# Two adjacency transfers ahead of x, with their degree sums taken while x is under way

## The edit

The queue carries transfers 0 and 1 of the adjacency, then x, then the rest. VectorE adds transfers 0 and 1 before it begins with x. TensorE no longer waits for the weights at its start, and takes the degrees of transfers 2 to 5 before it waits for h. In block 0 the added transfers become 0 and 1 in the place of 5, so TensorE has six direct ones where it had seven.

```diff
--- before.py
+++ after.py
@@ -13,7 +13,7 @@
 X_CHUNKS = (8, 8, 16, 16, 16)
 
 
-ADDED = tuple((0, k) for k in (5, 6, 7, 9, 10, 12, 13, 14, 15)) \
+ADDED = tuple((0, k) for k in (0, 1, 6, 7, 9, 10, 12, 13, 14, 15)) \
     + tuple((1, k) for k in (0, 1, 2, 4, 5, 6)) \
     + tuple((2, k) for k in (0, 1, 2)) \
     + tuple((3, k) for k in (0, 1, 2, 3, 4, 5))
@@ -21,7 +21,7 @@
 
 
 DEGREES = (
-    [((0, k), "load", k, 0, 4) for k in (0, 1, 2, 3, 4, 8, 11)] + [((1, 1), "sum", 15, 0, 4)],
+    [((0, 0), "load", k, 0, 4) for k in (2, 3, 4, 5)] + [((0, k), "load", k, 0, 4) for k in (8, 11)] + [((1, 1), "sum", 15, 0, 4)],
     [((1, 3), "load", 3, 0, 8), ((1, 7), "sum", 6, 0, 8), ((1, 7), "load", 7, 0, 8)],
     [((2, 3), "sum", 2, 0, 16), ((2, 3), "load", 3, 0, 16)],
     [((3, 1), "load", 0, 12, 16), ((3, 4), "sum", 2, 7, 12), ((3, 6), "load", 6, 0, 4),
@@ -56,6 +56,8 @@
     at = [[i for i, load in enumerate(loads) if load[0] == b] for b in range(BLOCKS)]
     SLOT = max(tiles * WIDTHS[b] for b, _, tiles in loads)
     SLOTS = 12
+    X_BEHIND = 2
+    SUMS_FIRST = 4
     all_added = [at[b][k] for b, k in ADDED]
     added = [[i for i in all_added if loads[i][0] == b] for b in range(BLOCKS)]
     turn_after = [at[b][k] for b, k in TURN_AFTER]
@@ -155,9 +157,10 @@
 
         @block.sync
         def _(sp):
-            sp.dma_start(x_sb[:, :], x[:, :]).then_inc(x_landed, 16)
             before = 0
             for i in range(len(loads)):
+                if i == X_BEHIND:
+                    sp.dma_start(x_sb[:, :], x[:, :]).then_inc(x_landed, 16)
                 if i >= SLOTS:
 
                     sp.wait_ge(loads_used, i - SLOTS + 1)
@@ -332,6 +335,8 @@
                 nc.vector.scalar_tensor_tensor(result[:, cols], tmp[:, cols], 0.0, x_sb[:, cols], ALU.max,
                                                ALU.add).then_inc(finished, 1)
 
+            for i in range(X_BEHIND):
+                add_up(i)
             centre(0)
             centre(1)
             variance(0)
@@ -344,7 +349,7 @@
                 normalise(c)
 
             for i in range(len(loads)):
-                if i in all_added:
+                if i in all_added and i >= X_BEHIND:
                     add_up(i)
                 for b in range(LAST):
                     if i == finish_after[b]:
@@ -397,6 +402,8 @@
                 last.then_inc(deg_ready, 1)
 
             def project(b):
+                if b == 0:
+                    pe.wait_ge(w_landed, 16)
                 if b < LAST:
                     pe.wait_ge(agg_copied, b + 1)
                 else:
@@ -422,7 +429,9 @@
                 last.then_inc(root_made, 1)
 
             pe.wait_ge(consts_ready, CONSTS)
-            pe.wait_ge(w_landed, 16)
+            for _, source, k, tile, upto in DEGREES[0][:SUMS_FIRST]:
+                pe.wait_ge(*landed(k))
+                degrees(0, source, k, tile, upto)
             normalised = 0
             for i, (b, first, tiles) in enumerate(loads):
                 while normalised < XCH and X_FROM[normalised] < first + tiles:
@@ -430,7 +439,7 @@
                     pe.wait_ge(h_ready, normalised)
                     if X_FROM[normalised - 1] == 0:
                         turn_own_h()
-                here = [(e, step) for e in range(BLOCKS) for step in DEGREES[e] if at[step[0][0]][step[0][1]] == i]
+                here = [(e, step) for e in range(BLOCKS) for step in DEGREES[e][SUMS_FIRST * (e == 0):] if at[step[0][0]][step[0][1]] == i]
                 for e, (_, source, k, tile, upto) in here:
                     if source == "sum":
                         degrees(e, source, k, tile, upto)
```

## What the kernel has to compute

```
# x (8192, 64) f32, adj (8192, 8192) f32 of zeros and ones, W (64, 128) f32
h    = maximum(layernorm(x), 0)
deg  = sum(adj, axis=1, keepdims=True)
nb   = adj @ h / maximum(deg, 1)
out  = x + relu(concatenate([h, nb], axis=1) @ W.T)
```

## Where the time went without the edit

| what | before |
|---|---|
| time, median of 3 runs (lowest to highest) | 121.79 us (121.71 to 122.0) |
| the profiled execution's own time | 122.16 us |
| its span on the slowest core (all cores) | 120.2 us (117.8 to 120.2) |
| TensorE busy with matmuls | 84.7 us, 70% |
| VectorE busy | 70.4 us, 59% |
| ScalarE busy | 12.1 us, 10% |
| DMA: mean rate over the span | 300 GB/s |
| largest share of the chain that ended last | DMA of the adjacency, 46% |

### Its profile

One profiled execution on the slowest core, in us unless ns is written; L12 is line 12 of the kernel. 1 busy time (PEld: TensorE's weight loads), 2 busy tenths in 40 slices (PEclk: granted clock), 3 DMA queues, 4 the chain that ended last, 5 costly groups with the idle time before them and its releaser, 6 DMA issues.

```text
span 120.2 us, 1836 instructions; the slowest of 8 cores (117.8 to 120.2 us)
## 1 busy us (share of the span) xinstructions
PE 84.7 (70%) x786; PEld 42.6 (35%) x786; DVE 70.4 (59%) x94; ACT 12.1 (10%) x23; POOL 1.3 (1%) x13
## 2 busy tenths in 40 slices
PE   0000004999999999785746949986879948997991
PEld 0000003224223323121102417643438846986750
DVE  0000858968869689999985257667700593069502
ACT  4000281030120320000000210000011000100000
POOL 4000000000000000000000000000000000000000
PEclk9999999999999999999999999999999999999998
DMA  3999999999999999999999999999999999999200
GB/s 87 258 287 259 311 346 319 324 341 338 352 335 338 341 352 322 343 341 363 330 346 346 338 343 338 335 349 327 343 333 354 316 327 315 317 286 319 77 0 11
DMA packets 6343, 36.09 MB, mean 300 GB/s; under 512 B 960, under 2 KB 1728, under 8 KB 2496
## 3 DMA queue, kind: packets, MB, share of 16 engines
q1 hardware_dynamic: 6192, 35.92, 90.4%
q10 hardware_dynamic: 144, 0.07, 0.3%
HBM read 35.72 MB, written 0.26 MB: 299 GB/s over the span
## 4 chain that ended last, share of the span: by engine, by line
DMA 55%; DVE 23%; PE 12%; ACT 4%; issue 3%; SPq 0%; DVEq 0%
DMA ring<-adj 46%; DMA x_sb<-x 10%; PE agg L366 7%; DVE h L260 4%; DVE neg_mean L258 4%; DVE var L268 4%; DVE h L280 3%; ACT sq L203 3%; PE quarters L383 3%; DVE acc L301 2%; PE proj L406 1%; PE deg L395 1%; DVE rstd L275 1%; ACT std L208 1%; DVE corr L278 1%
## 5 line engine op out<-in xcount | busy, mean ns | idle before, releaser
L366 PE MATMUL agg<-ring,h 128*64 128x128 f32 (+2 forms) x512 | 62.3, 387 | 10.9 <-DMA ring<-adj 10.7
L366 PEld LDWEIGHTS agg<-ring,h 128*64 128x64 f32 x512 | 31.2, 137 | 43.1 <-issue 21.8
L301 DVE TENSOR_TENSOR acc<-acc,ring 128x2048 f32<-128x2048 f32 (+4 forms) x16 | 31.5, 1967 | 5.0 <-DMA ring<-adj 4.0
L301 DVE TENSOR_TENSOR acc<-ring 128x2048 f32<-128x2048 f32 (+1 forms) x4 | 8.6, 2157 | 17.5 <-DMA ring<-adj 17.5
L383 PE MATMUL quarters<-ring,ones 128*32 128x128 f32 (+2 forms) x150 | 13.8, 447 | 1.7 <-DMA ring<-adj 1.7
L412 PE MATMUL h_tr<-ident,h 128*128 128x128 f32 x4 | 1.1, 427 | 19.6 <-DVE h L280 19.6
L258 DVE TENSOR_REDUCE neg_mean<-x_sb 128x16 f32<-128x1024 f32 (+1 forms) x5 | 5.0, 999 | 12.4 <-DMA x_sb<-x 12.4
L231 ACT COPY quarters_sb<-quarters 128x128 f32<-128x128 f32 (+2 forms) x4 | 1.5, 373 | 67.4 <-PE quarters L383 67.4
L412 PEld LDWEIGHTS h_tr<-ident,h 128*128 128x128 f32 x4 | 0.7, 216 | 19.6 <-issue 19.6
L203 ACT ACTIVATE sq<-h 128x1024 f32<-128x1024 f32 (+1 forms) x5 | 4.4, 886 | 26.1 <-DVE h L260 26.1
L268 DVE TENSOR_REDUCE var<-sq 128x16 f32<-128x1024 f32 (+1 forms) x5 | 5.0, 1003 | 3.4 <-ACT sq L203 3.4
(11 more groups left out here) (31 smaller groups left out, 20.0 us busy)
## 6 DMA issues: line engine op xcount, KB each, us to landing
ring<-adj SPq DMA_DIRECT2D x29, 1024.0 KB, 28.4
x_sb<-x SPq DMA_DIRECT2D x1, 2048.0 KB, 11.6
ring<-adj SPq DMA_DIRECT2D x1, 768.0 KB, 34.1
ring<-adj SPq DMA_DIRECT2D x1, 576.0 KB, 33.1
ring<-adj SPq DMA_DIRECT2D x2, 256.0 KB, 23.7
ring<-adj SPq DMA_DIRECT2D x1, 448.0 KB, 31.2
ring<-adj SPq DMA_DIRECT2D x1, 320.0 KB, 30.3
ring<-adj SPq DMA_DIRECT2D x2, 128.0 KB, 15.9
```

The source lines that it names most:

```text
L301: nc.vector.tensor_tensor(acc[b][:, 0:width(i)], so_far, loaded(i), ALU.add).then_inc(loads_added, upto - counted[0])
L366: last = nc.tensor.matmul(agg[b][half * D:(half + 1) * D, 0:W], h[:, tile * D:(tile + 1) * D], loaded(i)[:, t * W:(t + 1) * W], start=(til ...
```

## Timing with the edit

Slower: a run takes 1.4% more time than it did.

| what | before | after |
|---|---|---|
| time, median of 4 runs each | 121.9 us | 123.01 us |
| ratio, with its 95% interval | | 1.014 (1.0093 to 1.0188) |
| the profiled execution's own time | 122.16 us | 123.39 us |
| its span on the slowest core (all cores) | 120.2 us (117.8 to 120.2) | 121.5 us (118.8 to 121.5) |
| TensorE / VectorE busy | 84.7 / 70.4 us | 85.7 / 72.7 us |

The changed kernel is slower: by 1.4% in the ratio, whose interval is 1.0093 to 1.0188. The ratio is not the quotient of the two medians, which lie 0.9% apart; by either figure the sign is clear, and the size is not known closer than that interval. The page after has these lines on clock, DMA and rate, in 40 slices of 3.04 us.

The account below looks back on a forecast made before the run. The prediction took the stream of transfers to bound the kernel and put the sum on the path that sets the end at 0, so it forecast an unchanged 121.9 us, between 121.3 and 122.7 us.

Parts of the forecast that it names:

- The stream of transfers is not touched: Transfer queue: no byte leaves the stream, and about 12 us of queued work remains, so the end moves by 0.
- x lands 6.4 us later, and the work on h ends 6.4 us later: VectorE's start: x behind 2.1 MB lands near 18.7 us, not 12.35 us; h ends near 51.9 us, not 45.53 us.
- The direct sums, taken off the time behind h, repay TensorE's late start: TensorE: five direct degree sums, about 1.06 us each, leave the time behind h; it meets the stream near 53 us.
- The sum of block 0 is ready at 70.2 us, and TensorE waits 2.8 us for it: VectorE's eight adds after h: sum ready at 70.2 us instead of 64.9 us; TensorE wanted it at 67.38 us.
- TensorE's idle time afterwards absorbs it: TensorE after block 0's sum: idle time, such as 1.16 us before 84.22 us, absorbs the 2.8 us wait before 110 us.
- The strongest way to slower: a thinner stream, and the wait of 2.8 us carried to the last landing: Stream thins around 54 to 70 us, wait reaches the last landing: 124.6 us; chance of slower by over 0.3% 0.23.

## Looking back

### Why the prediction was wrong

The forecast was no change, 121.9 us within 121.3 to 122.7 us; measured were 123.01 us, with a ratio to the kernel before of 1.014 (1.0093 to 1.0188). **The main cause: the four degree sums placed ahead of TensorE's first work on h held up ScalarE, and through it VectorE, so the sum of the added transfers of block 0, which TensorE multiplies with ones, came so late that TensorE sat idle 6.84 us and could not make that up before the end.** With ScalarE's square and root of one chunk put ahead of its held-up copy, and nothing else changed, the changed kernel took 121.28 us instead of 123.37 us in the same group of runs, where the kernel before took 121.36 us. With the four sums put back to their turn, it took 121.71 us there.

- *The stream of transfers is not touched.* Right. Its mean rate was 297 GB/s against 300 GB/s, and the last full slices end near 110 us in both profiles. The slots stayed supplied.
- *x lands 6.4 us later, and the work on h ends 6.4 us later.* The first half was nearly right (7.2 us). The second was wrong: the work on h ended 10.4 us later, at 55.95 us instead of 45.53 us. Of the 4.0 us beyond the forecast, 0.8 us are x's and 3.2 us are ScalarE's. It had to copy the transposed h before it could square chunk 2, and the transpose stood behind the four sums on TensorE. With x behind two transfers as the only change, VectorE was free for the adds at 52.37 us and the time did not move (123.68 us against 123.6 us, ratio 1.0004, at most 1.0046).
- *The direct sums, taken off the time behind h, repay TensorE's late start.* This is the step that failed. The prediction priced the sums as 1.06 us each, and put at nothing both the wait for their data and what it does to the work that stands behind them. Transfers 3 to 5 land at about 25.6, 28.5 and 31.8 us, while the first h is ready at 26.65 us. TensorE, which takes its products in program order, therefore transposed h only at 33.69 us and made its first product with h at 34.73 us. Each early sum also took 1.94 us instead of 1.06 us. In the kernel before, its first wait for a landing came at 49.75 us and not at 53.02 us, as the prediction read it; in the changed kernel no such wait came from its first product with h to its end, so it never met the stream again. That lateness of TensorE by itself turned out free; the price is in the transpose, which ScalarE's copy waited for, and VectorE behind ScalarE. The Trainium skill, "PSUM — Partial Sum Buffer", section "Engine vs sequencer instructions", says that ScalarE's and VectorE's queues are strictly first in, first out and that matrix products start in program order; the trace agrees, with ScalarE's copy idle 7.14 us ahead of a square whose data had been ready for 3.2 us.
- *The sum of block 0 is ready at 70.2 us, and TensorE waits 2.8 us for it.* It was ready at 75.1 us and the wait was 6.84 us. The 4.9 us more are 3.2 us of the held-up copy, 0.8 us of x, and 0.8 us because eight adds took 19.1 us and not 18.3 us, with rounding. Without the held-up copy the wait was 4.02 us, and the time that of the kernel before.
- *TensorE's idle time afterwards absorbs it.* The mechanism was right, and its capacity was never added up. TensorE had 7.3 us of waits between the sum of block 0 and the end in the kernel before. Needed now were 7.74 us (the sum starts at 75.12 us instead of 67.38 us) and about 2.3 us of slow clock: the sum took 1.94 us instead of 1.06 us, and the two products behind it 5.32 us instead of twice 1.95 us. Of these 10.0 us the waits gave back 6.9 us (one of 0.46 us stayed), and products and sums that take a little less time back to back about 1.9 us. At the last sum of ten products TensorE was still 1.3 us late (112.59 us against 111.27 us), and the span is 1.3 us longer. With waits of 2.65 us (the four sums back in their turn) and 4.02 us (ScalarE's order changed) in the place of 6.84 us, the ratio was 1.0042 (1.0012 to 1.0072) and 1.0017 (0.998 to 1.0053).
- *The strongest way to slower: a thinner stream, and the wait of 2.8 us carried to the last landing.* The wait for the sum was the right place, but it went past the stream and not through it: TensorE no longer waited for landings, and from 75 us on the chain that ended last holds TensorE and VectorE, and no transfer of the adjacency.

That TensorE's own late start is the cost was a good rival until the reordering of ScalarE was tried: there TensorE starts with h at 33.98 us, 7.4 us later than where the four sums were in their turn, and the time is that of the kernel before. That the loss was chance is out as well: the changed kernel, timed again, had a ratio of 1.018 (1.0143 to 1.0217). The price of the slow clock apart from that of the idle time was not measured by itself. An estimate from the sum above, for this one core: the slow clock took 2.3 us and only 1.3 us were missing at the end, so the idle time without it might have been absorbed.

### What to carry to other kernels

Work moved ahead of a wait fills it only if its own inputs arrive before the wait ends: compare the landing of each transfer with the moment the old wait ended, since an engine that works in order passes any excess on to all behind it. Then follow who reads that engine's next result; here a small copy on a third engine doubled as a gate for the slowest chain. And slack has an amount: add up the idle time left after the new wait, with the slower clock that followed the pause here, before calling the wait hidden.

### What the hardware showed that was not expected

- The granted clock of TensorE was 1.00 up to 72 us, fell in the pause of 6.84 us that ended at 75.12 us to 0.50, its lower level of 1.2 GHz, and came back to 1.00 by 81 us. After a pause of 4.02 us it was 0.50 from 72 to 75 us, and after one of 2.65 us, with another of 1.47 us close ahead of it, likewise; around a pause of 1.02 us no dip shows. The Trainium skill, "TensorE: Matmul & The Clock Gate", section "What's actually happening", says that a clock gate halves the rate by how busy the engine has lately been; the trace agrees, with 0.50 in these stretches.
- The four early sums took 1.94 us each, as long as the sum at 75.12 us, where the granted clock was at 0.50, while the granted clock between 20 and 34 us is shown as 1.00. The first sum of the kernel before, at 20.61 us, took 1.94 us as well, and its later ones 1.06 us. So the clock row and the durations disagree on the early stretch, and no run here settles which is right; the duration is what a sum of costs has to use.
